# Attention with transposed inputs, one product for rows and logits, and packed constants

### Which function is being tuned?

```python
query = seq2 + b_self
key = concatenate([seq1 + b_prev, seq2 + b_self], 1)
value = concatenate([seq1, seq2], 1)
score_prev = einsum('bhqd,bhkd->bhqk', q, k[:, :, :l1]) * SCALE      # masked by seq_len1
score_self = (q * k[:, :, l1:]).sum(-1, keepdims=True) * SCALE
weights = softmax(concatenate([score_prev, score_self], -1))
attn = einsum('bhqk,bhkd->bhqd', weights[..., :-1], v[:, :, :l1])
attn = attn + weights[..., -1:] * v[:, :, l1:]
attn = attn.transpose(0, 2, 1, 3).reshape(b, l2, H * DH) @ Wo + bo
gate_scores = attn @ gate_w + gate_b                                  # then top 2 of 24, experts, layer 2
...
```

### What was edited?

The host lays out the inputs already transposed (`x` and `fside` side by side), so the two transposes on TensorE and the copy on ScalarE go. Constants that were loaded one by one are packed into a few arrays, with the heads of `Wv` and the rows of `Wo` reordered. Two head groups accumulate into one row of `psO`: half the row's weights are the zeros of the neighbour. The turn of the result is two plain transposes. `Wo @ gate` is computed once, and one product gives the attention rows and the logits. Self values stay in PSUM. The pipeline has 20 steps, and the slots of a sequence are computed at the end of the step in which its ranks are. GpSimd issues the scatter behind `expand`, and waits for it there.

```diff
-                    sp.wait_ge(x_in_ps, i - 1)
-                sp.dma_start(xin[p][:, :], a["x"][bass.ds(i, 1)].rearrange("o t d -> (o t) d")).then_inc(s_in[p], 16)
-                sp.dma_start(fin[p][:, :], a["fside_BxSxS_0"][bass.ds(i, 1)].rearrange("o t d -> (o t) d")).then_inc(s_in[p], 16)
+                    sp.wait_ge(mid_in_ps, i - 1)
+                sp.dma_start(xfT[p][:, :], a["xfT"][bass.ds(i, 1)].rearrange("o d t -> (o d) t")).then_inc(s_in[p], 16)
 
             load(0, 0, 0)
-
-            for dst, name in ((wq, "Wq"), (wk, "Wk")):
-                sp.dma_start(dst[:, :], a[f"L0_cond_{name}"]).then_inc(w_att, 16)
-            for n, ap in enumerate((a["L0_cond_b_prev"].rearrange("a b d -> d (a b)"),
-                                    a["L0_cond_b_self"].rearrange("a b d -> d (a b)"),
-                                    a["L0_cond_bk"].unsqueeze(1), a["L0_cond_bq"].unsqueeze(1))):
-                sp.dma_start(cols[:, n:n + 1], ap).then_inc(w_att, 16)
-            sp.dma_start(lens_i[:, :], a["itok_B_18_1004"].unsqueeze(0).broadcast_to([P, B])).then_inc(w_att, 16)
-            sp.dma_start(wv[:, :], a["L0_cond_Wv"]).then_inc(w_att, 16)
+            sp.dma_start(first_w[:, :], a["first_w"]).then_inc(w_att, 16)
+            sp.dma_start(ints[:, :], a["ints"]).then_inc(w_att, 16)
             load(1, 1, 0)
-
-            sp.dma_start(types_i[:, :], a["itok_B_0_2"].unsqueeze(0).broadcast_to([P, B])).then_inc(w_rest, 16)
-            sp.dma_start(wo[:, :], a["L0_cond_Wo"]).then_inc(w_rest, 16)
-            sp.dma_start(cols[:, 6:7], a["L0_cond_bv"].unsqueeze(1)).then_inc(w_rest, 16)
-            sp.dma_start(cols[:, 4:5], a["L0_cond_bo"].unsqueeze(1)).then_inc(w_rest, 16)
-            sp.dma_start(cols[0:A1, 5:6], a["L1_cond_b1"].unsqueeze(1)).then_inc(w_rest, 16)
-            for dst, ap, n in ((boB, a["L0_cond_bo"], P), (gate0bB, a["L0_ffn_gate_b"], E0)):
-                sp.dma_start(dst[:, :], ap.unsqueeze(0).broadcast_to([P, n])).then_inc(w_rest, 16)
-            sp.dma_start(gate0[:, :], a["L0_ffn_gate_w"]).then_inc(w_rest, 16)
+            sp.dma_start(wog[:, 0:P], a["L0_cond_Wo"]).then_inc(w_rest, 16)
+            sp.dma_start(rest_w[:, :], a["rest_w"]).then_inc(w_rest, 16)
...
             def dispatch(i, p, n):
-                if active(i, 6):
-                    pool.wait_ge(slots_ready, i - 5)
-                    if known(i) and i == 6:
+                expand(i, p)
+                if known(i):
+                    second_layer_constants(i - 1)
+                if active(i, 5):
+                    pool.wait_ge(slots_ready, i - 4)
+                    if known(i) and i == 5:
                         pool.wait_ge(listed, 16 * (RUNS * E0 // (P // 2) + 1))
                     carry(pool)
                     for k in range(2):
-                        g.indirect_dma_start(ids_dram.rearrange("r (t o) -> (r t) o", o=1), bass.IndirectOffsetOnAxis(ap=slots[p][:, k:k + 1], axis=0),
-                                             tok[p][:, :], None).then_inc(scattered, 16)
-                expand(i, p)
-                if known(i):
-                    second_layer_constants(i)
-                if active(i, 6):
-                    pool.wait_ge(scattered, 32 * (i - 5))
+                        g.indirect_dma_start(ids_dram.rearrange("r (t o) -> (r t) o", o=1), bass.IndirectOffsetOnAxis(ap=slots[1 - p][:, k:k + 1], axis=0),
+                                             tok[1 - p][:, :], None).then_inc(scattered, 16)
+                    pool.wait_ge(scattered, 32 * (i - 4))
                     carry(pool)
-                    g.tensor_scalar(tok[p][:, :], tok[p][:, :], float(2 * P), None, ALU.add).then_inc(tok_next, 1)
-                    pool.wait_ge(tok_next, i - 5)
+                    g.tensor_scalar(tok[1 - p][:, :], tok[1 - p][:, :], float(2 * P), None, ALU.add).then_inc(tok_next, 1)
+                    pool.wait_ge(tok_next, i - 4)
...
+                a, o = g // 2, g % 2
                 for t in range(NG):
-                    m = pe.matmul(psO[32 * t:32 * (t + 1), g * P:(g + 1) * P], v32[q][:, NJ * t + g, :],
-                                  pT[g % 2][:, t * P:(t + 1) * P], start=True, stop=True)
+                    at = 32 * place(g, t) - 16 * o
+                    m = pe.matmul(psO[32 * t:32 * (t + 1), a * P:(a + 1) * P], v_flat[q][:, at:at + 32],
+                                  pT[g % 2][:, t * P:(t + 1) * P], start=(o == 0), stop=(o == 1))
...
-                    pe.matmul(ps_aT, wo[:, :], attT[p][:, :], start=True, stop=True).then_inc(aT_in_ps, 1)
...
-                    o = ps_o.rearrange("p (t g c) -> p g t c", t=NG, g=NJ)
-                    for g in range(NJ):
-                        m = pe.matmul(o[:, g, :, :], oT[:, g * P:(g + 1) * P],
-                                      ident[:, :].rearrange("p (t c) -> p t c", t=NG)[:, :, 0:DH + 1], start=True, stop=True)
+                    for h in range(2):
+                        m = pe.transpose(ps_o[:, h * P:(h + 1) * P], oT[:, h * P:(h + 1) * P], ident[:, :])
+                if active(i, 4):
+                    if known(i) and i == 4:
+                        pe.wait_ge(wog_ready, 1)
+                    m = pe.matmul(ps_a, attT[p][:, :], wog[:, :], start=True, stop=True)
                 if active(i, 5):
...
-                    m = pe.matmul(ps_self, prod[:, :], ind[:, :], start=True, stop=True)
-                if m is not None:
-                    m.then_inc(mid_in_ps, 1)
...
-                    pe.transpose(ps_xf[:, 0:P], xin[p][:, :], ident[:, :])
-                    pe.transpose(ps_xf[:, P:2 * P], fin[p][:, :], ident[:, :]).then_inc(x_in_ps, 1)
-                if active(i, 4):
-                    pe.wait_ge(mid_read, i)
-                    pe.wait_ge(aT_ready, i - 3)
-                    pe.matmul(ps_a, attT[p][:, :], wo[:, :], start=True, stop=True)
-                    pe.matmul(ps_lg, aT[p][:, :], gate0[:, :], start=True, stop=True).then_inc(y_in_ps, 1)
...
-                    s.activation(xfT[1 - p][:, :], ps_xf, ACT.Identity).then_inc(x_read, 1)
...
-                    s.activation(oT, psO[:, :], ACT.Identity).then_inc(oT_ready, 1)
+                    s.activation(oT, psO[:, 0:2 * P], ACT.Identity).then_inc(oT_ready, 1)
...
-                    s.activation(vs[1 - p][:, :], ps_vs, ACT.Identity)
...
-                    s.activation(aT[p][:, :], ps_aT, ACT.Identity, bias=cols[:, 4:5]).then_inc(aT_ready, 1)
...
-                    s.activation(v32[1 - p][:, :, 0:DH], ps_v.rearrange("p (h d) -> p h d", h=H), ACT.Identity, scale=km)
-                    s.activation(v32[1 - p][:, :, DH:DH + 1], ones_h[:, :, :], ACT.Identity, scale=km).then_inc(v_ready, 1)
+                    s.activation(v32[1 - p][:, :, 0:VW], ps_v1, ACT.Identity, scale=km).then_inc(v_ready, 1)
...
-                hd = lambda t: t[:, :].rearrange("p (h d) -> p h d", h=H)
-                if known(i) and i == 1:
-                    types_constants()
-                    dve.wait_ge(pool_const, CONSTS)
-                if active(i, 5):
-                    cl.start(i - 5)
-                    dve.wait_ge(y_in_ps, i - 4)
-                    cl.add(v.tensor_tensor(lg[:, :], ps_lg, gate0bB[:, :], ALU.add))
-                    v.tensor_tensor(a_all[:, bass.ds(i - 5, 1), :].rearrange("p o d -> p (o d)"), ps_a, boB[:, :], ALU.add).then_inc(a_ready, 1)
+                hd = lambda t: t.rearrange("p (h d) -> p h d", h=H)
                 below_maximum(i, p, 0)
-                slot_stages(i, p)
+                pick_stages(i, p)
 
 
                 below_maximum(i, p, 1)
                 if active(i, 3):
                     dve.wait_ge(ws_ready, i - 2)
-                    dve.wait_ge(v_ready, i - 2)
-                    v.tensor_tensor(hd(t1), hd(vs[1 - p]), ws[1 - p][:, :].unsqueeze(2).broadcast_to([P, H, DH]), ALU.mult).then_inc(t1_ready, 1)
-                pick_stages(i, p)
+                    v.tensor_tensor(hd(t1[:, :]), hd(ps_vs[1 - p]), ws[1 - p][:, :].unsqueeze(2).broadcast_to([P, H, DH]), ALU.mult).then_inc(t1_ready, 1)
 
 
                 if active(i, 1):
...
                     atleast(dve, mid_in_ps, i - 1)
                     v.scalar_tensor_tensor(out=prod[:, :], in0=ps_ks, scalar=cself[:, 0:1], in1=qb[:, :],
                                            op0=ALU.add, op1=ALU.mult).then_inc(prod_ready, 1)
+                if known(i) and i == 1:
+                    types_constants()
+                    dve.wait_ge(pool_const, CONSTS)
                 below_maximum(i, p, 2)
 
 
-                if not known(i) or 1 <= i <= B + 4:
-                    dve.wait_ge(mid_in_ps, i)
-                if active(i, 5):
-                    cr.start(i - 5)
-                    cr.add(v.tensor_tensor(rank[:, :], ps_rank, held[:, :], ALU.add))
-                    cr.add(v.tensor_tensor(held[:, :], ps_tot, held[:, :], ALU.add))
+                dve.wait_ge(mid_in_ps, i)
                 if active(i, 3):
```

(174 more changed lines are left out.)

51 lines of the change are left out of this document (10 added, 41 removed).

### What did one profiled run look like?

How to read it: one execution, slowest core, us unless ns; L and a number is a source line. 1 busy time by engine, 2 the same in 40 slices (tenths; PEclk the granted TensorE clock), 3 DMA queues, 4 the chain that set the end, 5 groups by cost and what they waited for, 6 DMA issues and landing times.

```text
span 558.5 us, 11862 instructions
## 1 busy us (share of the span) xinstructions
PE 431.6 (77%) x2822; PEld 294.7 (53%) x2823; DVE 272.1 (49%) x1040; ACT 260.5 (47%) x802; POOL 236.6 (42%) x317
## 2 busy tenths in 40 slices
PE   3789999999999961299999992054877677999960
PEld 2455556556656440188888881013453544777740
DVE  3455677767676766022222227336444443555533
ACT  1278777878777741044555440043443312333320
POOL 3411243334433423355545534773774050555550
PEclk9999999999999985599999997557797899999995
DMA  2009977567545401256676661130110011222207
GB/s 55 24 12 240 315 165 153 124 159 174 137 118 164 134 11 41 54 146 176 171 175 170 182 166 30 43 89 19 52 55 29 11 41 46 65 72 69 72 23 225
DMA packets 74120, 58.74 MB, mean 105 GB/s; under 512 B 9203, under 2 KB 62966, under 8 KB 73956
## 3 DMA queue, kind: packets, MB, share of 16 engines
q1 hardware_dynamic: 61924, 46.06, 30.9%
q0 software_dynamic: 5824, 9.37, 7.1%
q10 hardware_dynamic: 6336, 2.89, 1.8%
HBM read 35.60 MB, written 23.21 MB: 105 GB/s over the span
## 4 chain that ended last, share of the span: by engine, by line
PE 61%; DVE 11%; issue 8%; ACT 7%; DMA 6%; POOL 4%; SPq 1%; ACTq 1%; POOLq 0%; DVEq 0%
PE bank L861 9%; PE bank L855 7%; PE bank L735 6%; PE bank L725 6%; PE bank L995 6%; ACT ps L1041 5%; PE bank L1013 3%; POOL qexp L681 3%; PE bank L748 3%; PE bank L800 2%; DMA expert_tokens<-tok,slots 2%; PE bank L1012 2%; PE bank L959 2%; PE bank L1003 2%; PE bank L950 1%
## 5 line engine op out<-in xcount | busy, mean ns | idle before, releaser
L1132 ACT ACTIVATE hT<-bank,w 128x128 f32<-128x128 f32 x176 | 50.7, 368 | 71.6 <-PE bank L855 71.4
L1041 ACT ACTIVATE ps<-bank,ntop 128x128 f32<-128x128 f32 x256 | 72.9, 375 | 7.4 <-DVE ntop L1284 7.3
L725 PE MATMUL bank<-qexp 128*128 128x512 f32 x128 | 69.8, 628 | 0.8 <-POOL qexp L619 0.8
L655 POOL DMA_INDIRECT xt<-attention_output,row_r x45 | 43.7, 971 | 36.4 <-POOL row_r L652 34.8
L704 POOL DMA_INDIRECT layer_outputs<-w_all x40 | 39.3, 982 | 46.6 <-DVE w_all L1622 43.6
L1282 DVE TENSOR_REDUCE mx<-bank 128x4 f32<-128x512 f32 x64 | 44.1, 689 | 29.5 <-PE bank L725 25.3
L735 PEld LDWEIGHTS bank<-ident,ps 128*128 128x128 f32 x256 | 28.1, 142 | 53.4 <-ACT ps L1041 47.3
L1051 ACT ACTIVATE pT<-bank 128x512 f32<-128x512 f32 x64 | 38.2, 597 | 37.6 <-PE bank L735 37.6
L629 POOL DMA_INDIRECT expert_tokens<-tok,slots x32 | 32.6, 1020 | 53.5 <-DVE slots L1301 46.2
L861 PE MATMUL bank<-w_all,hT 128*128 x352 | 50.7, 287 | 4.4 <-issue 1.4
L855 PE MATMUL bank<-xT,w 128*128 128x128 f32 x352 | 49.4, 285 | 1.1 <-DVE xT L1440 0.6
(11 more groups left out here) (279 smaller groups left out, 863.6 us busy)
## 6 DMA issues: line engine op xcount, KB each, us to landing
w<-in_L_ffn_w_dram SPq DMA_DIRECT2D x44, 258.0 KB, 3.1
layer_rows<-fill SPq DMA_DIRECT2D x10, 910.0 KB, 8.9
w_all<-in_L_ffn_w_dram SPq DMA_DIRECT2D x24, 256.0 KB
expert_outputs<-zrow SPq DMA_DIRECT2D x5, 768.0 KB
expert_outputs<-yb ACTq DMA_DIRECT2D x44, 64.0 KB, 2.8
w_all<-layer_rows SPq DMA_DIRECT2D x40, 65.0 KB, 1.8
qexp<-layer_outputs SPq DMA_DIRECT2D x4, 512.0 KB, 5.8
aux<-in_L_ffn_b_dram SPq DMA_DIRECT2D x1, 1536.0 KB, 8.9
```

Source lines behind the costliest of these rows:

```text
L655: g.indirect_dma_start(xt[r][:, :], None, at_dram.rearrange("b t d -> (b t) d"), bass.IndirectOffsetOnAxis(ap=row_r[r][:, 0:1], axis=0)).t ...
L725: pe.matmul(psA[j % 2][:, :], qexp[p][:, j, :], kexp[p].rearrange("p g k -> p (g k)"), start=True, stop=True).then_inc(a_in_ps, 1)
L1041: m = s.activation(ps[g % 2][:, t, :], psA[g % 2][:, t * P:(t + 1) * P], ACT.Exp, bias=ntop[:, h:h + 1])
L1132: s.activation(hT[r % 2][:, c, :], banks[c][:, 0:P], ACT.Gelu, bias=w1[r][:, F0 + c:F0 + c + 1]).then_inc(gelu_done, 1)
```

### What were the times without the change?

| what | value |
|---|---|
| median of 3 executions | 561.96 us |
| the profiled execution | 560.28 us |
| its span in the trace | 558.5 us |
| TensorE, VectorE, ScalarE, GpSimd busy | 77%, 49%, 47%, 42% of the span |
| TensorE busy from 60 to 180 us | 39.08, 39.31 and 39.37 us of each 40 us |
| ScalarE busy there | 30.64, 31.52 and 31.38 us |
| VectorE busy there | 28.89, 28.27 and 28.27 us |
| DMA share there | 0.76, 0.67 and 0.54 |
| TensorE busy from 220 to 235 us | 1.06 us of 15 us |

### What did the forecast say?

The prediction took TensorE, hardly ever idle, to bound the repeated steps, with the scatter as a second limit. Gains of 7 us in the steps, 7 at the start and 1.5 at the end sum to 15.5 us: 547 us, between 537 and 556.

### Faster or slower?

Run time went up by 0.66%.

The changed kernel takes 565.53 us, before 561.96 us (medians of 11 runs each). The ratio is 1.0066, with a 95% interval from 1.0044 to 1.0089: slower, though by less than 2%. One execution of the kernel before was in a slow state, at 584.71 us, and the ratio leaves it out. The profiled execution took 566.62 us, with a span of 564.8 us, 6.3 us longer than before.

A forecast was written before the change was run, and what follows sets the result against it.

The forecast's parts named there:

- The start: Before the first keys: fewer loads ahead and most masks moved behind the keys take 7 us off.
- The scatter as a second limit: In repeated steps, expansion waits for the whole scatter: 22.6 us must fit into two steps, 11.3 us a step.
- the 9.5 us: Time GpSimd is held from the slots to the counter's step, in the round of two steps.
- the way from the scores to the slots: In a step with scatters, slots come about 11 us after its first scores.
- A gain of 0.7 us in the other steps: Repeated steps: TensorE loses near 1.3 us a step, 0.7 us of it shows; 10 of 15 steps gain, 7 us.
- The end: The closing series of scatters gains 1.5 us.
- The strongest other side: Scatter behind weight loads takes 13 us: 13 us steps, ten cost 18 us, start returns 7, 573 us; slower: chance 0.07.

### Why was the prediction wrong?

The prediction was 547 us, from 537 to 556, and the measured time is 565.53 us. **The main cause is the place of one wait: GpSimd waits for a step's scatter before it expands the next step's keys, so the scores wait for the scatter.** With that wait alone moved behind the expansion, the changed kernel takes 549.54 us, 1.95% faster than before and not 0.66% slower; with the new slots and scatter order alone put into the old kernel, that one takes 576.68 us, 2.8% slower.

With the wait moved the time lies inside the predicted range. What the prediction had wrong is what the scatters do to the steps.

The parts, by the start of the fifth and the sixteenth expansion and of the read of the lists in the profiles of before and after:

- *The start, forecast to gain 7 us, was right.* The first expansion starts at 8.23 us, not at 16.66, and the fifth at 50.08, not at 59.65: 9.6 us ahead, with the gain of the early steps in it.
- *The scatter as a second limit was the right mechanism, and the pace that it sets is the step that failed.* The prediction saw that GpSimd would wait for the whole scatter ahead of an expansion. It put 11 us from a step's first scores to the slots, 9.5 us of scatter and 2.1 us of expansion into a round of two steps, so 11.3 us a step, the pace of before; it then let only half of ten steps gain nothing, and counted 7 us of gain. From the fifth to the sixteenth expansion a step takes 139.6 / 11 = 12.7 us, before 124.5 / 11 = 11.3: eleven steps lose 15.2 us. About half of that is one step.
- *The first scatter was far longer than the 9.5 us.* GpSimd's timeline of the kernel after, around it:

```profile
50.08 1.04 POOL L593 TENSOR_TENSOR qexp<-kA,rowmask 128x512 f32<-128x512 f32 x1 [8.48 <-DVE kA L1297]
...
58.28 0.97 POOL L609 DMA_INDIRECT expert_tokens<-tok,slots  x1 [0.31 <-issue]
69.00 0.23 POOL L613 TENSOR_SCALAR tok<-tok 128x1 f32<-128x1 f32 x1 [9.75 <-DMA expert_tokens<-tok,slots]
69.31 1.04 POOL L593 TENSOR_TENSOR qexp<-kA,rowmask 128x512 f32<-128x512 f32 x1
```

From its slots, at 55.66 us, to the end of the counter's step it is 13.6 us. This step takes 19.2 us, before 11.5: 7.7 us lost. With the wait moved the first scatter lands no sooner, 10.2 us after its issue, but the step takes 10.6 us.
- *In the ten steps behind it the way from the scores to the slots was sized 2 us short.* They take 12.0 us each, before 11.3: 7.5 us lost. Four rounds of two steps, between the first scores at 71.41, 95.88, 120.55, 144.23 and 167.97 us, take 23.7 to 24.7 us, where 22.6 were forecast. In them the slots come 12.8 to 13.4 us after the first scores, not 11; the counter's step ends 8.0 to 9.0 us later, not 9.5; expansion and gaps take 2.5 to 2.7 us, not 2.1. Both steps of a round share its length, so none of them gains. No row stood behind the 11 us, and what makes it 13 stays open. The clock, which fell behind some of the waits, isn't the whole of it: in the last of the four rounds it was 1.00 throughout, and the slots still came 12.8 us after the scores.
- *A gain of 0.7 us in the other steps held only ahead of the scatters.* From the second to the fifth expansion a step takes 10.5 us, before 11.3. With scatters, but free of the wait, it takes 11.0 us, 0.3 less than before, although TensorE is busy for about 0.9 us less in it (10.2 us, before 11.1). TensorE's transposes then wait for ScalarE's exponentials, 8.9 us in 120 us, before 0.9. That the chain of maxima and exponentials sets the pace there, with picks, ranks and slots in it on VectorE, is read from the trace; no run shows it, and moving the slots alone showed no price (548.64 us against 549.54).
- *The end, forecast to gain 1.5 us, was right.* From the sixteenth expansion to the read of the lists it is 40.9 us, before 42.6.
- *The strongest other side was a scatter that takes 13 us, and steps of 13 us.* From the slots to the end of the counter's step the first scatter did take 13.6 us; those of the four rounds took 8.0 to 9.0. That the eleven steps come near 13 us in the mean is luck: it is one step of 19.2 us and ten of 12.0. As a whole the scatters land sooner after (4.6 us in the median, 6.1 before); what grew is what waits for them.

Sum: 9.6 ahead, 15.2 lost, 1.7 regained: the lists are read at 230.58 us, before at 226.67, 3.9 us later. The span is 6.3 us longer; the last 2.4 us lie behind the attention. The old kernel with the new order takes as long there as before (331.9 and 331.8 us), the changed ones 1.8 to 3.3 us more. Why was not tried, and with one profile each it stays open.

### What carries over to other kernels?

An in-order engine that issues a transfer and waits for it in the same breath lends the transfer's whole time to whatever stands next in its program. When work is moved inside a pipeline, write down the round from the first use to the next: its length, divided by the steps it spans, is a floor under the step, and less work elsewhere does not lower it. A wait for a transfer belongs just ahead of what needs it, here the next counter step, behind all that doesn't. And the time of a transfer that can hold up a step is worth reading from its slowest instance as well: here one step out of eleven made half of the loss.

### What did the runs show of the hardware?

A wait on TensorE could cost more than itself. Six times in the repeated steps of the changed kernel the scores waited for the expansion. Behind idle times of 6.68, 1.96, 2.12 and 3.42 us the granted clock stood at 0.50, about 1.2 of 2.4 GHz, for some 3 to 5 us of the work that followed; behind 1.18 and 1.40 us it stayed at 1.00. The windows of the kernel after around the wait of 1.18 us:

```profile
142.00:144.20 2.20, 1.06 (x13) 0.52 (x11) 2.04 (x5) 0.73 (x3) 2.08 (x2) 1.00 0.56 122
144.20:148.00 3.80, 3.51 (x19) 1.50 (x19) 2.86 (x17) 2.69 (x10) 1.07 (x1) 1.00 1.01 282
```

Where the clock fell, behind the wait of 2.12 us, the first products took twice their time, 1.84 us more. In the length of a round that does not show: 24.5, 24.7 and 23.7 us with a fallen clock, 23.7 us without. In the run with the wait moved the clock was 1.00 in each stretch of 40 us from 60 to 180 us, with TensorE busy for 36.6 to 37.4 us of each.

A scatter of 128 words in the changed kernel landed in 2.2 us at best, 4.6 us in the median and 10.5 us at most, the longest in the stretch from 58 to 70 us, where the DMA engines were busy throughout by the profile (share 1.06). The Trainium skill (DMA: Bandwidth & Descriptors, Anatomy of one DMA — SWDGE (gpsimd) path) puts the fixed part of such a transfer at about 2.0 us; the shortest in the trace agrees. What made the others longer no run here shows.
